# Decoder layer: per-chunk bounds in the cross-attention stage, values copied by ScalarE, batch 1's layer norm split between ScalarE and VectorE

## The edit

ScalarE, not VectorE, copies the values of each head group from PSUM (`leave`). Batch 1's attention layer norm is cut in two: ScalarE scales and shifts each tile (`second_units`), and VectorE multiplies by gamma and adds the sum, in halves of four tiles. The flag of batch 1 becomes one flag for each of its chunks, and the transposes and query projection of its second chunk move from the end of chunk 1 into chunk 2. The output bias is added to batch 1's rows by VectorE in chunk 2, no longer by GpSimd. The flags' bounds are computed in another order within the last attention group, too. The diff, cut to its core:

```diff
-        def needed(on, eng, which, at=0):
+        def needed(on, eng, which):
 
             eng.wait_ge(flag_set, which + 1)
-            flag = on.alloc_register(f"flag_{which}_{at}_{on.engine.name}")
+            flag = on.alloc_register(f"flag_{which}_{on.engine.name}")
             on.reg_load(flag, flags[0:1, which:which + 1])
             return eng.If_ne(flag, 0)
+
+        def with_maxima(on, eng, ch, body, counts=()):
+
+
+            eng.wait_ge(flag_set, FLAG_OF[ch] + 1)
+            flag = on.alloc_register(f"flag_of_{ch}_{on.engine.name}")
+            on.reg_load(flag, flags[0:1, FLAG_OF[ch]:FLAG_OF[ch] + 1])
+            with eng.If_ne(flag, 0):
+                body()
+            if ch == 2 and counts:
+                with eng.If_eq(flag, 0):
+                    for s, step in counts:
+                        eng.sem_inc(s, step)
 
...
-            def shift_batch(b, row):
-                rows = x_sb[:, CP * b:CP * (b + 1), :]
-                return nc.gpsimd.tensor_tensor(rows, rows, row.unsqueeze(1).to_broadcast([P, CP, D]), ALU.add)
-
-            for b in range(B):
-                pool.wait_ge(*((xh_ready, NT + CP), (second_ready, CP))[b])
-                shift_batch(b, xbu_sb).then_inc(x_shifted, 1)
+            pool.wait_ge(xh_ready, NT + CP)
+            nc.gpsimd.tensor_tensor(x_sb[:, 0:CP, :], x_sb[:, 0:CP, :], xbu_sb.unsqueeze(1).to_broadcast([P, CP, D]),
+                                    ALU.add).then_inc(x_shifted, 1)
             pool.wait_ge(xs_zero, 16 * 9)
 
...
+            def leave(n):
+
+                if n >= 2:
+                    act.wait_ge(o2_tr_done, n - 1)
+                act.wait_ge(pv2_done, n + 1)
+                nc.scalar.copy(o2_tr[:, n % 2, :], ps[:, 4, :]).then_inc(o2_out, 1)
...
             def second_rows(i):
-                act.wait_ge(second_shift, 1)
+                act.wait_ge(second_shift, 2)
                 for t in range(CP + CHUNK * i, CP + CHUNK * (i + 1)):
                     nc.scalar.activation(xh[:, t, :], x_sb[:, t, :], ACT.Identity, scale=rstd[:, t:t + 1],
                                          bias=shift[:, t:t + 1]).then_inc(second_ready, 1)
+
+            def second_units(i):
+                act.wait_ge(second_shift, 1)
+                for t in range(CP + CHUNK * i, CP + CHUNK * (i + 1)):
+                    nc.scalar.activation(xh[:, t, :], xh[:, t, :], ACT.Identity, scale=rstd[:, t:t + 1],
+                                         bias=shift[:, t:t + 1]).then_inc(unit_ready, 1)
 
...
-                with needed(nc.scalar, act, 1 + b, i):
-                    act.wait_ge(shift2_out[b], 48 * (i + 1))
+                with_maxima(nc.scalar, act, ch, lambda: act.wait_ge(shift2_out[b], 48 * (i + 1)))
...
+                        if pr == 1 and hg >= 1:
+                            leave(NG * ch + hg - 1)
                         if ch >= 2 and (hg, pr) == (0, 0):
                             pair_weights(ch - 2)
                         if ch % 2 == 1 and (hg, pr) == (0, 1):
                             turned_outputs(ch - 1)
+                        if ch == 0 and (hg, pr) in ((1, 1), (2, 1)):
+                            second_units(hg - 1)
                         if ch == 1 and (hg, pr) in ((0, 1), (2, 1)):
                             second_rows(hg // 2)
-                        if ch == 1 and (hg, pr) == (1, 1):
-                            second_columns(0)
-                        if ch == 1 and (hg, pr) == (2, 0):
-                            second_queries(0)
-                        if ch == 1 and (hg, pr) == (2, 1):
-                            second_halves(0)
+                        if ch in (1, 2) and (hg, pr) == (1, 1):
+                            second_columns(ch - 1)
+                        if ch in (1, 2) and (hg, pr) == (2, 0):
+                            second_queries(ch - 1)
+                        if ch in (1, 2) and (hg, pr) == (2, 1):
+                            second_halves(ch - 1)
                         if ch >= 1 and (hg, pr) == (3, 0):
                             turned_rows3(ch - 1)
                 if ch >= 1:
                     gate_logits(ch - 1)
-                if ch == 1:
-                    second_columns(1)
-                    second_queries(1)
-                    second_halves(1)
+                leave(NG * ch + NG - 1)
...
-            def cross_sizes(n):
-
-                dve.wait_ge(q2_ready, NG + 1)
-                link(nc.vector.tensor_reduce(size[:, :, 0], sizes[:, :, 0, 0:n], AX.X, ALU.max))
+            def cross_sizes(first, end):
+
+                link(nc.vector.tensor_reduce(size[:, :, 0], sizes[:, :, 0, first:end], AX.X, ALU.max))
...
-                nc.vector.tensor_reduce(sizes[:, :, 0, bass.ds(g, 1)], pair_q, AX.X, ALU.max, apply_absolute_value=True)
+                link(nc.vector.tensor_reduce(sizes[:, :, 0, g:g + 1], pair_q, AX.X, ALU.max, apply_absolute_value=True))
+
+            def split_pair(g):
+                pair_q = ps[:, 7, :].rearrange("p (m n) -> p m n", m=KC)
...
             for g in range(NG - 1):
                 pair_rows_of(g)
+                split_pair(g)
                 outputs_out(1, g)
                 group_outputs(1, g)
             pair_rows_of(NG - 1)
-            outputs_out(1, NG - 1, lambda: cross_sizes(NG))
+            cross_sizes(0, NG)
+            outputs_out(1, NG - 1, lambda: split_pair(NG - 1))
             bound_flag(float(DH) ** -0.5, 1, 4, link)
             group_outputs(1, NG - 1)
 
...
-            def second_scaled():
-                for t in second:
-                    last = nc.vector.scalar_tensor_tensor(out=xh[:, t, :], in0=xh[:, t, :], scalar=mv[:, t, 0:1],
-                                                          in1=attn_g_sb, op0=ALU.subtract, op1=ALU.mult)
-                link(last)
-
-            def second_added():
-                for t in second:
-                    last = nc.vector.scalar_tensor_tensor(out=x_sb[:, t, :], in0=xh[:, t, :], scalar=rstd[:, t:t + 1],
-                                                          in1=x_sb[:, t, :], op0=ALU.mult, op1=ALU.add)
-                link(last)
+            def second_scaled(i):
+                rows = slice(CP + CHUNK * i, CP + CHUNK * (i + 1))
+                dve.wait_ge(unit_ready, CHUNK * (i + 1))
+                link(nc.vector.tensor_tensor(xh[:, rows, :], xh[:, rows, :], attn_g_sb.unsqueeze(1).to_broadcast([P, CHUNK, D]), ALU.mult))
+
+            def second_added(i):
+                rows = slice(CP + CHUNK * i, CP + CHUNK * (i + 1))
+                link(nc.vector.tensor_tensor(x_sb[:, rows, :], x_sb[:, rows, :], xh[:, rows, :], ALU.add))
 
...
-            def leave(n):
-
-                if n >= 2:
-                    dve.wait_ge(o2_tr_done, n - 1)
-                dve.wait_ge(pv2_done, n + 1)
-                nc.vector.tensor_copy(o2_tr[:, n % 2, :], ps[:, 4, :]).then_inc(o2_out, 1)
...
+            def second_shifted():
+
+                dve.wait_ge(second_ready, CP)
+                nc.vector.tensor_tensor(x_sb[:, CP:NT, :], x_sb[:, CP:NT, :], xbu_sb.unsqueeze(1).to_broadcast([P, CP, D]),
+                                        ALU.add).then_inc(x_shifted, 1)
+
             dve.wait_ge(seen_ready, 1)
             cross_maxima(0)
             for ch in range(NT // CHUNK):
                 b, i = divmod(ch, 2)
                 n = NG * ch
                 if ch == 2:
-                    second_rest(1)
-                    second_sizes(1)
-                    cross_sizes(2)
-                    second_split(1)
                     divide(n - 1)
-                    bound_flag(float(DH) ** -0.5, 2, 4, link)
                 if ch >= 1:
                     cross_maxima(ch)
                 if ch == 0:
                     dve.wait_ge(att_done, B * NG)
                     second_moments(xh)
                     second_root(1e-3)
-                    leave(n)
-                    second_scaled()
+                    second_normalised()
                     divide(n)
-                    leave(n + 1)
-                    second_added()
+                    second_scaled(0)
+                    second_added(0)
+                    divide(n + 1)
+                    second_scaled(1)
+                    second_added(1)
+                    divide(n + 2)
                     second_moments(x_sb)
-                    divide(n + 1)
-                    leave(n + 2)
                     second_root(1e-5)
                     second_normalised()
-                    divide(n + 2)
                 else:
                     if ch != 2:
                         divide(n - 1)
@@ -1398,21 +1423,21 @@
                     if ch == 2:
                         place(ch - 2)
                     moments3(ch - 1)
-                    leave(n)
                     root3(ch - 1)
                     divide(n)
                     normalise3(ch - 1)
-                    if ch == 1:
-                        second_rest(0)
```

(62 more changed lines are left out.)

## What the kernel has to compute

```python
x = x + attn(_layernorm(x))        # out = (out - mu) / sqrt(var + EPS) * gamma + beta at the end of attn
x = x + xattn(_layernorm(x), ctx_1024, ctx_1024, mask)
x = x + ffn(_layernorm(x))

# xattn, 16 heads of 16:
q = query @ Wq / scale;  k = key @ Wk / scale;  v = value @ Wv
scores = where(mask == 0, -1e9, q @ k.T)
out = (softmax(scores) @ v) @ Wu + bu
# ffn: probs = softmax(flat @ gate_W); the top two experts of a row, with their weights
```

## The kernel as it stood

| what | before |
|---|---|
| time, median of 3 runs (lowest to highest) | 862.06 us (856.72 to 862.58) |
| the profiled execution: its time, its span | 858.68 us, 856.5 us |
| busy: TensorE, VectorE, ScalarE, GpSimd | 749.8, 379.4, 397.9, 146.3 us |
| first exponential of chunks 1, 2 and 3 at | 392.66, 443.19, 460.94 us |
| stretch 383.0 to 392.6: TensorE busy, granted clock | 4.82 us, 0.67 |
| stretch 416.0 to 443.0: TensorE busy, granted clock | 19.93 us, 0.68 |
| stretch 443.0 to 461.0: TensorE, VectorE, ScalarE busy | 16.65, 12.52, 9.56 us |

### Its profile

How to read it: one execution, slowest core, us unless ns; L and a number is a source line. 1 busy time by engine, 2 the same in 40 slices (tenths; PEclk the granted TensorE clock), 3 DMA queues, 4 the chain that set the end, 5 groups by cost and what they waited for, 6 DMA issues and landing times.

```text
span 856.5 us, 17765 instructions
## 1 busy us (share of the span) xinstructions
PE 749.8 (88%) x6649; PEld 444.1 (52%) x6650; DVE 379.4 (44%) x1041; ACT 397.9 (46%) x493; POOL 146.3 (17%) x126
## 2 busy tenths in 40 slices
PE   2997998999999999868878796899999999999830
PEld 1453444456644444425445474566766766766620
DVE  5681220201155454496656642344444444444337
ACT  2556986888889898634433322211211211221123
POOL 5000150010000000200214133143222122122410
PEclk9996998999999999998789888999999999999985
DMA  9689989994417338094499665444444445444443
GB/s 211 158 220 163 299 63 254 227 267 51 56 23 95 46 51 93 3 176 176 72 133 284 197 228 185 126 115 121 109 113 123 118 103 123 120 100 125 79 117 98
DMA packets 94707, 116.15 MB, mean 136 GB/s; under 512 B 14652, under 2 KB 79382, under 8 KB 94612
## 3 DMA queue, kind: packets, MB, share of 16 engines
q1 hardware_dynamic: 87484, 105.78, 54.0%
q0 software_dynamic: 7152, 9.38, 6.6%
HBM read 72.80 MB, written 42.32 MB: 134 GB/s over the span
## 4 chain that ended last, share of the span: by engine, by line
PE 75%; DVE 13%; DMA 4%; issue 3%; ACT 2%; POOL 2%; SPq 1%; DVEq 0%; POOLq 0%; ACTq 0%
PE ps L1734 15%; PE ps L2044 14%; PE ps L2061 14%; PE ps L1711 13%; PE ps L2052 3%; PE ps L1871 2%; PE ps L1693 1%; DMA head_rows<-const_head_rows 1%; PE ps L1940 1%; PE ps L1749 1%; PE ps L1787 1%; PE ps L1910 1%; PE ps L2034 1%; PE ps L1839 1%; DMA sums_by_row<-arena 1%
## 5 line engine op out<-in xcount | busy, mean ns | idle before, releaser
L795 ACT ACTIVATE arena<-ps 128x1024 f32<-128x1024 f32 x256 | 241.8, 1033 | 45.6 <-PE ps L1734 45.1
L1734 PE MATMUL ps<-arena 99*32 99x512 bf16 x2048 | 170.7, 394 | 8.8 <-issue 5.4
L1711 PE MATMUL ps<-arena 128*32 128x256 f32 x2048 | 166.6, 385 | 1.7 <-issue 1.6
L2044 PE MATMUL ps<-arena 128*128 x280 | 129.2, 605 | 0.5 <-ACT arena L901 0.5
L2061 PE MATMUL ps<-arena,xh_tag 128*128 x560 | 126.8, 379 | 1.7 <-DVE xh_tag L1459 1.7
L2061 PEld LDWEIGHTS ps<-arena,xh_tag 128*128 128x128 f32 x560 | 103.7, 190 | 15.0 <-issue 2.4
L901 ACT COPY arena<-ps 128x256 f32<-128x256 f32 x35 | 13.0, 372 | 202.9 <-PE ps L2034 202.9
L713 POOL DMA_INDIRECT sums_by_row<-arena x39 | 60.3, 1547 | 228.4 <-DVE arena L1481 227.2
L1711 PEld LDWEIGHTS ps<-arena 128*32 128x32 f32 x2048 | 70.7, 112 | 52.5 <-issue 6.6
L1454 DVE TENSOR_TENSOR xh_tag<-ps,xh_tag 128x1024 f32<-128x1024 f32 x35 | 42.9, 1225 | 91.6 <-PE ps L2044 91.6
L1734 PEld LDWEIGHTS ps<-arena 99*32 99x32 bf16 x2048 | 43.4, 96 | 75.9 <-ACT arena L795 48.6
(11 more groups left out here) (238 smaller groups left out, 824.0 us busy)
## 6 DMA issues: line engine op xcount, KB each, us to landing
xh_tag<-in_L_ffn_b SPq DMA_DIRECT2D x35, 512.0 KB, 3.7
rows_by_expert<-arena SPq DMA_DIRECT2D x9, 1950.0 KB, 20.4
arena<-in_L_ffn_W SPq DMA_DIRECT2D x16, 1024.0 KB, 13.7
arena<-k_parts SPq DMA_DIRECT2D x48, 128.0 KB
arena<-q_parts SPq DMA_DIRECT2D x48, 128.0 KB
arena<-q_parts SPq DMA_DIRECT2D x24, 256.0 KB, 9.4
q_parts<-arena SPq DMA_DIRECT2D x12, 384.0 KB, 2.9
arena<-rows_by_expert SPq DMA_DIRECT2D x35, 130.0 KB, 2.1
```

Source lines behind the costliest of these rows:

```text
L795: nc.scalar.activation(probs_of(stage, h), ps[:, 2 * (u % 2):2 * (u % 2) + 2, :].rearrange("p a n -> p (a n)"), ACT.Exp, scale=float(D) ** ...
L1711: last = nc.tensor.matmul(ps[32 * h:32 * h + 32, 4 + half, at:at + 256], v_grp[n % 2][:, kt, h, :], probs_of(stage, h)[:, 256 * part:256 * ...
L1734: last = nc.tensor.matmul(ps[c:c + 32, 2 * (u % 2) + half, :], k_stk[buf][:, h, P * st + c:P * st + c + 32], q_stk[buf][:, h, 512 * half:5 ...
L2044: last = nc.tensor.matmul(ps[:, half, :], xs_t[:, buf, k, :], w1_sb[:, bass.ds(e, 1), k, 512 * half:512 * (half + 1)].squeeze(1), start=(k ...
```

## On the chip

Slower: a run takes 0.96% more time than it did.

The change makes the kernel slower: 868.88 us against 860.12 us for the kernel before (medians of 18 runs each), a ratio of 1.0096 with a 95% interval of 1.0071 to 1.0120. The profiled execution took 864.25 us, with a span of 862.4 us. One run of the kernel before beside the experiments was a slow one, 2676.0 us, and no ratio contains it.

A forecast was written before the change was run, and what follows sets the result against it. It took a chain of short dependent steps across TensorE, VectorE and ScalarE as the bound, no engine full. Terms -2.5 - 11 + 9 - 2 gave about 6.5 us gained: 855 us predicted, range 844 to 864.

The forecast's parts named there:

- the length of the round trip: Chunk 3's query parts, made in chunk 2: store and reload through memory take another 10 to 12 us after the split.
- The term of +9 us: Chunk 2: its query work comes back there, so chunk 3 starts some 27 us after chunk 2, not 18; 9 us lost.
- The end of chunk 0: TensorE's 5.41 us idle for VectorE's copy: ScalarE now copies, but division and moments still wait for exponentials; 2 to 3 us gained.
- The eight scaling activations: End of chunk 0: they delay ScalarE's last exponentials, for which the third head group's division and the moments wait; no separate size.
- The boundary to chunk 2: Gate products' end to chunk 2's first scores: second transposes, projections and bound leave; 25.6 us becomes 14.3, 11 us gained.
- The choosing, divisions and turn: Between batches: choosing, bound, two divisions and a turn remain, about 6 us, before the old 8.3 us.
- its old 8.3 us: Last stretch before chunk 2's first scores (433.84 to 442.12 in the kernel before): claimed to stay as it was.
- Chunk 3: Chunk 3 finds VectorE's work done: 2 us back.
- The strongest case that the prediction made against itself: Chunk 3's query reload lands later beside weight loads, ScalarE's copies hold back exponentials: 11 us eaten, 866 us; no chance of its own.

## Looking back

### Why the prediction was wrong

The main cause of the outcome: the query parts of chunk 3 go to memory and come back, and from the store's issue to the landing of the last of six loads this took 19.2 us (446.85 to 466.1). The change produces these parts inside chunk 2, 15 us after its start, instead of ahead of it, so the trip ends 14 us after TensorE has run out of work: 14.7 us idle. With this one part undone the kernel took 856.95 us, 0.9934 of before (0.9904 to 0.9965); with this part alone it took 875.28 us, 1.0156 of before (1.0116 to 1.0196); with half of chunk 3's loads left out, the idle time fell to 7.5 us and the kernel took 862.20 us. By these ratios and medians the move costs 12 to 14 us, and the rest of the change gains 4 to 6 us.

**The step that failed: the length of the round trip.** The prediction put store and reload at 10 to 12 us and chunk 2 at 27 us, and measured were 19.2 us and 36.3 us (first exponential of chunk 2 to that of chunk 3). It saw that the work comes back in chunk 2, and its time for the end of the split held: 17 us after the chunk's start forecast, 15.4 us measured (446.8 against 431.4). But it took the issue of the last load (442.76 in the kernel before) for the end of the trip. The landing stood in the kernel before's own trace, 12.4 us after the issue; nothing there waited for it, so it was no row of any wait. The term of +9 us was +18.5 us. That is 9.5 us of a miss of about 15 us (-6.5 forecast, +8.3 by the stages): with this term alone put right the sum is +3 us, and most of the rest lies at the boundary below.

**The end of chunk 0: 2 to 3 us gained forecast, 2.0 us measured.** ScalarE takes over the copy that TensorE had waited 5.41 us for. From the first exponential to the first copy of the turned outputs it took 24.6 us, 26.6 before; 24.3 with ScalarE's new work but not the move, 27.4 with the move alone. As forecast, the division of the third head group and the moments behind it still stood ahead of chunk 0's outputs: TensorE waited another 3.28 us for the division of the last group, made after them. The eight scaling activations, which the prediction had delay the last exponential, hardly did: it started 13.1 us after the first, 12.8 before.

**The boundary to chunk 2: 11 us gained forecast, 5.6 us measured.** The second chunk's transposes, projection and bound did leave this stretch. From the end of the gate products to chunk 2's first scores it took 16.9 us (414.49 to 431.42), 25.6 before and 14.3 forecast: 8.7 us gained there. The choosing, divisions and turn took 6.1 us, as forecast (6); the stretch from the turn of the outputs to chunk 2's scores, which the prediction kept at its old 8.3 us, took 10.8 us (420.58 to 431.42). The add of the products ran 6.64 us, 5.96 before, most of it on the lower clock (granted 0.55 of full speed in that stretch), and chunk 2's own reload, issued up to 417.5 and landing up to 12.8 us later (430.3), came in after it: TensorE's idle 1.55 us ends 1.1 us behind that landing, and the reload's rows name the wait. The overlooked landing failed here as well: in the kernel before, chunk 2's last load landed at 437.6 (issued 424.0, 13.6 us), only 4.5 us ahead of the scores at 442.12, so that this stretch could not give up 11 us unless the trip also began earlier.

Then 3.2 us were lost earlier, in chunk 1. Ahead of its first product, the turn of the outputs took 1.97 us, 1.09 before, and the scores behind it 0.63 us each, 0.38 before: 1.3 us. The product itself took 4.92 us and not 3.72: 1.2 us. The wait for ScalarE's copy ahead of the gate products took 1.54 us, 0.90 before: 0.6 us. TensorE had idled 3.28 us just before the turn, and its granted clock read 0.50 and 0.72 in the two stretches that followed; in the kernel before it idled too, 5.41 us, but other work stood between that and the product, which ran at 1.00. Together chunk 2 was 5.6 us nearer to chunk 0's outputs, not 11.

**Chunk 3: 2 us gained forecast, because it would find VectorE's work done; 2.6 us measured** (27.5 us from its first exponential to its turned outputs, 30.1 before). Neither part gave it alone: 29.5 us with the move alone, 30.0 us with ScalarE's new work alone.

**The strongest case that the prediction made against itself** named the reload of chunk 3's queries, but with two causes that the runs do not bear out. The weight loads behind it play no part: held back until the reload had landed, the kernel took 868.86 us and the last load 13.3 us instead of 13.1. The copies that ScalarE took over do not hold back the exponentials enough to cost anything on balance: with them and without the move the kernel is faster than before.

By the measured stages the sum is -2.0 - 5.6 + 18.5 - 2.6 = +8.3 us, from one profile of each kernel, and the medians differ by 8.8 us.

### What to carry to other kernels

Before moving a producer later, take the whole latency to its consumer, up to the landing of the last transfer and not to its issue, and compare it with the work left in between. A transfer that nothing waits for is missing from waits and chain, and its length must be looked up separately. Undo the parts of a bundled change one at a time: here a loss of 12 to 14 us hid a gain of 4 to 6 us.

### What the runs showed of the hardware

**This reload is slow though the engines read as busy.** Six loads of 256 KB, each into 16 partitions in runs of 1 KB, moved at 115 to 126 GB/s with a DMA share of 1.17 to 1.18, and finished one after another, about 2.2 us each; the weight loads behind them moved at 412 GB/s at a share of 1.04. Half the loads took 7.2 us less. The store of the same parts, two of 384 KB from 128 partitions and also in runs of 1 KB, moved at 339 GB/s at a share of 1.02, so runs of 1 KB alone do not make a transfer slow, at least in that direction. The Trainium skill, in "SBUF — State Buffer", section "Door 1: The DMA port swizzle", says that the rate depends on how many of the 16 ports the partitions reach: by its mapping 16 neighbouring partitions reach 4, a quarter of its 436 GB/s, an estimate of 109 GB/s. The 115 to 126 GB/s measured are near it, if a little above; no run changed the partitions of a load, so that this is the cause was not shown.

**TensorE's clock.** In the 14.7 us without work the granted clock read 0.50 from 453.40 on, that is 1.2 of 2.4 GHz, and it still read 0.50 in the first 3 us of chunk 3, where scores took 0.63 to 0.65 us each; in the kernel before, at full clock, they took 0.38 us. The clock can fall without such a wait: with only the second chunk's queries put back to the end of chunk 1, TensorE was busy without a gap from 454 to 460, and its granted clock read 1.00 up to 457, 0.84 up to 458 and 0.50 from there to 460, where the product with the values took 1.93 us instead of 1.07. Why it fell there the runs do not tell.

**VectorE beside GpSimd.** The same split of 128x512 from two inputs took 5.21 us while GpSimd's addition of 4.52 us ran (in the kernel before, and again with the move alone) and 1.29 us where that addition was gone (in the changed kernel, and with the queries put back).

**Left open.** The variant with the queries put back was 0.35% to 0.96% faster than before (3 to 8 us), while its profile, the slowest of its runs, shows chunk 3's turned outputs only 1.4 us nearer to the first exponential of chunk 0 (121.0 against 122.4 us); chunk 0 gained 2.3 us there, and chunk 2, with the lower clock at its end, lost 1.2 us. Where the rest of its gain lies, the runs do not tell. Nor do they tell why the profile of the move alone took 369.6 us from chunk 3's turned outputs to the end, where the other five took 365.5 to 366.6.
